# The last pair's expert tiles scattered from SBUF to places that their rows carry and then loaded, the last sum on VectorE, and another order of steps

**Profile.** How to read it: one execution, slowest core, us unless ns; L and a number is a source line. 1 busy time by engine, 2 the same in 40 slices (tenths; PEclk the granted TensorE clock), 3 DMA queues, 4 the chain that set the end, 5 groups by cost and what they waited for, 6 DMA issues and landing times.

```text
span 505.6 us, 9891 instructions
## 1 busy us (share of the span) xinstructions
PE 423.3 (84%) x2902; PEld 327.2 (65%) x2902; DVE 340.5 (67%) x814; ACT 318.4 (63%) x830; POOL 297.1 (59%) x218
## 2 busy tenths in 40 slices
PE   4469999998999999898898699989889999973440
PEld 1146565554465488777786589988889899972330
DVE  4799899999999999999799959434400020015651
ACT  3658583843593787886895488475677676644231
POOL 1167376535889773389594588844454454448650
PEclk8569999999999999999999799999999999995555
DMA  5799978985989799989977999476776878722211
GB/s 146 227 419 347 356 272 306 285 325 143 308 332 381 243 360 330 330 299 398 307 215 262 340 339 337 125 213 181 190 225 183 251 213 223 198 74 69 78 52 41
DMA packets 78946, 125.46 MB, mean 248 GB/s; under 512 B 7848, under 2 KB 51504, under 8 KB 74800
## 3 DMA queue, kind: packets, MB, share of 16 engines
q1 hardware_dynamic: 74800, 116.44, 70.2%
q0 software_dynamic: 4096, 8.40, 5.4%
HBM read 105.94 MB, written 18.87 MB: 247 GB/s over the span
## 4 chain that ended last, share of the span: by engine, by line
PE 30%; DVE 25%; issue 16%; DVEq 9%; ACT 9%; DMA 6%; SPq 2%; POOL 1%; POOLq 0%; ACTq 0%
PE out_ps L1180 9%; DVEq L467 9%; DVE u_ps L856 8%; DVE hs L865 6%; PE hid_ps L1168 5%; PE y_ps L1086 4%; DMA xt<-slots_in 3%; ACT hid_t L783 3%; PE y_ps L1144 3%; PE u_ps L1168 2%; DMA c_rep<-rows_dram 2%; ACT mix L801 1%; PE misc L1138 1%; PE misc L1130 1%; DVE mix L996 1%
## 5 line engine op out<-in xcount | busy, mean ns | idle before, releaser
L612 POOL TENSOR_TENSOR ch<-hs,c_rep 128x1024 f32<-128x1024 f32 x64 | 150.8, 2358 | 67.7 <-DVE hs L865 57.3
L865 DVE TENSOR_TENSOR_SCAN hs<-ab,u_ps 128x512 f32<-128x512 f32 x128 | 150.3, 1205 | 0.1
L735 ACT ACTIVATE ab<-dt,decay 128x512 f32<-128x512 f32 x128 | 89.3, 721 | 38.6 <-DVE hs L865 38.5
L1180 PE MATMUL out_ps<-w_f,hid_t 128*128 x736 | 99.9, 279 | 8.4 <-ACT hid_t L783 4.9
L1180 PEld LDWEIGHTS out_ps<-w_f,hid_t 128*128 128x128 f32 x736 | 89.6, 192 | 13.9 <-issue 12.7
L1144 PE MATMUL y_ps<-none 128*128 128x512 bf16 x399 | 98.2, 382 | 0.0
L628 POOL DMA_INDIRECT slots_in<-x,pos x64 | 63.9, 999 | 39.9 <-PE out_ps L1180 19.1
L783 ACT ACTIVATE hid_t<-hid_ps,w_tile 128x128 f32<-128x128 f32 x236 | 66.9, 374 | 26.8 <-PE hid_ps L1168 19.0
L856 DVE TENSOR_TENSOR u_ps<-b_rep,gx_ps 128x512 f32<-128x512 f32 x128 | 83.0, 680 | 0.9 <-DMA b_rep<-rows_dram 0.7
L1086 PE MATMUL y_ps<-ident,ch 128*128 128x128 f32 x512 | 67.8, 276 | 7.4 <-POOL ch L612 7.2
L1086 PEld LDWEIGHTS y_ps<-ident,ch 128*128 128x128 f32 x512 | 58.6, 142 | 17.7 <-POOL ch L612 13.5
(11 more groups left out here) (126 smaller groups left out, 481.0 us busy)
## 6 DMA issues: line engine op xcount, KB each, us to landing
b_rep<-rows_dram SPq DMA_DIRECT2D x64, 512.0 KB
c_rep<-rows_dram SPq DMA_DIRECT2D x32, 1024.0 KB, 5.4
w_tile<-w_rows SPq DMA_DIRECT2D x92, 258.0 KB
slots_in<-zeros SPq DMA_DIRECT2D x4, 1472.0 KB, 10.6
slots_out<-ot SPq DMA_DIRECT2D x44, 128.0 KB
xt<-slots_in SPq DMA_DIRECT2D x20, 256.0 KB
x<-x SPq DMA_DIRECT2D x8, 256.0 KB, 4.7
out<-mix SPq DMA_DIRECT2D x8, 256.0 KB
```

What stands on the lines that cost most here:

```text
L612: nc.gpsimd.tensor_tensor(ch[:, n % NCH], hs[:, n % NH], c_rep[:, r // 2, 2 * (r % 2):2 * (r % 2) + 2].rearrange("p n t -> p (n t)"), ALU. ...
L735: nc.scalar.activation(ab[:, i % NA], dt[:, b % 2], ACT.Exp, scale=decay[:, 2 * r + h:2 * r + h + 1]).then_inc(s["decayed"], 1)
L865: nc.vector.tensor_tensor_scan(hs[:, n % NH, h * T:(h + 1) * T], ab[:, i % NA], u_ps[i % NU][:], 0.0, ALU.mult, ALU.add).then_inc(s["scann ...
L1180: last = nc.tensor.matmul(out_ps[:, j * D:(j + 1) * D], hid_t[:, q % NHT, c * P:(c + 1) * P], w2_f[:, bass.ds(e * HC * D + c * D, D)], sta ...
```

**Starting point.**

- median of 3 runs: 508.01 us (505.89 to 510.18)
- the profiled execution: 507.61 us
- its span, first to last instruction: 505.6 us
- busy: PE, DVE, ACT, POOL: 423.3, 340.5, 318.4, 297.1 us
- mean granted PE clock: 0.922

**Task.**

```python
# state-space layer: xn = layernorm(layernorm(x)) * gamma + beta, 16 states per channel
dt = softplus(xn @ W_dt.T + b_dt);  A = -exp(A_log)
B_in = xn @ W_B.T;  C_in = xn @ W_C.T
h[t] = exp(dt[t] * A) * h[t-1] + dt[t] * B_in[t] * xn[t]
y[t] = sum over n of C_in[t, n] * h[t, :, n]
x = x + layernorm(y + D_param * layernorm(x))
# experts: 8 of them, 128 -> 512 -> 128, the best 2 for each row
z = layernorm(x)
p = softmax(z @ gate_w + gate_b);  values, chosen = top_k(p, 2)
out_e = relu(z @ w1[e] + b1[e]) @ w2[e] + b2[e]
x = x + layernorm(values[0] * out_chosen[0] + values[1] * out_chosen[1])
```

**Change tried.**

1. For the last group (`SENT`) each row carries one number more, its place in a DRAM tensor `yg_dram`. `x2` and `slots_in3` get a 129th column; `id_shift` (DVE) adds 1024 to it between the scatter to a row's first and to its second expert; `tile_ids` (DVE) takes it from the loaded tile as integers, with a spare place for empty slots. After `tile_keep`, POOL scatters the tile itself to those places (`tile_send`, 23 indirect transfers of 128 rows), and when all have landed SP loads each of the two sequences with two plain transfers of 256 KB (`yg_load`). The 12 stores and 16 gathers of that group go.
2. `add` moves from POOL to DVE.
3. Most urgencies in `tasks` have other numbers, `ROW_GAP` is 1.3 in place of 2.0, and so the order of steps differs on every engine.

```diff
-ROW_DMA, ROW_GAP = ("scatter", "gather"), 2.0
+ROW_DMA, ROW_GAP = ("scatter", "gather", "tile_send"), 1.3
...
-        at(1, "rows_out", b, 0, ("rows", b, 0), ("b_spread", n0 - PAIRS - 1, 0), ("spread", b - 2, NC - 1))
+        at(12.5, "rows_out", b, 0, ("rows", b, 0), ("b_spread", n0 - PAIRS - 1, 0), ("spread", b - 2, NC - 1))
...
-                at(2, "scatter", b, r, ("slots", g, 0), ("clear", g, 0))
+                at(2, "scatter", b, r, ("slots", g, 0), ("clear", g, 0), *([("id_shift", b, 0)] if g == SENT and r >= K else []))
...
+                if g == SENT:
+                    for j in range(STORES[m][2]):
+                        at(3, "tile_send", STORES[m][1] + j, 0, ("tile_keep", m, 0), ("tile_ids", LOAD_OF[STORES[m][1] + j], 0))
...
+            if g == SENT:
+                at(0.5, "yg_load", b, 0, ("weigh", END - 1, 0), *(("tile_send", q, 0) for q in range(TILE0[g], TILE0[g + 1])))
+            for r in range(TOPK * K if g != SENT else 0):
...
+            def yg_load(b, _):
+
+                for o in range(NO):
+                    sp.wait_ge(sent[o], 16 * tiles_sent(o, len(STORES)))
+                sp.wait_ge(s["weighed"], END)
+                for c in range(TOPK):
+                    row = c * SENT_ROWS + (b - FIRST[SENT]) * T
+                    sp.dma_start(yg(b)[:, K * c:K * (c + 1), :], yg_dram[row:row + T, :].rearrange("(k p) d -> p k d", p=P)
+                                 ).then_inc(gathered[b], 16)
...
+            def tile_send(q, _):
+
+                m = STORE_OF[q]
+                pool.wait_ge(s["tile_copied"], m + 1)
+                pool.wait_ge(s["dst_ready"], LOAD_OF[q] - FIRST_SENT + 1)
+                j, i = q - STORES[m][1], q - TILE0[SENT]
+                nc.gpsimd.indirect_dma_start(
+                    out=yg_dram, out_offset=bass.IndirectOffsetOnAxis(dst[:, i:i + 1], 0),
+                    in_=ot[:, m % NO, j * D:(j + 1) * D], in_offset=None).then_inc(sent[m % NO], 16)
...
+            def add(b, _):
+
+                dve.wait_ge(s["result_ready"], b + 1)
+                nc.vector.tensor_tensor(mix[:, b % NMIX], mix[:, b % NMIX], x1[:, K * b:K * (b + 1), :],
+                                        ALU.add).then_inc(s["out_ready"], 1)
...
+            def id_shift(b, _):
+
+                dve.wait_ge(scattered[b % NX2], 16 * (TOPK * K * (b // NX2) + K))
+                nc.vector.tensor_scalar(ids(b), ids(b), float(SENT_ROWS), None, ALU.add).then_inc(s["id_shifted"], 1)
+
+            def tile_ids(m, _):
+
+                g, q, n = LOADS[m]
+                dve.wait_ge(tile_loaded[m % NB], 16 * (m // NB + 1))
+                i = q - TILE0[g]
+                nc.vector.tensor_tensor(dst[:, i:i + n], xt[:, m % NB, 0:n, D], spare[:, i:i + n], ALU.min).then_inc(s["dst_ready"], 1)
```

More of the change, by code:

```diff
@@ L95 @@
 LANDING = {"weights_2": 15.0, "clear": 16.0, "rows_out": 2.0, "spread": 5.5, "b_spread": 4.0, "tile_weights": 3.5, "tile_load": 2.8,
-           "tile_store": 2.8, "store": 2.5, "scatter": 2.4, "gather": 2.4}
+           "tile_store": 2.8, "store": 2.5, "scatter": 2.4, "gather": 2.4,
+           "tile_send": 2.4, "yg_load": 3.0}
 HOP = 0.18
 WARM, WARM_UP, HEAD_WARM = 0.26, 12.0, 10
-ROW_DMA, ROW_GAP = ("scatter", "gather"), 2.0
+ROW_DMA, ROW_GAP = ("scatter", "gather", "tile_send"), 1.3
 ON = {
-    "DVE": "stats shift_all gx drive scan y_stats x1 x1_shift gate_bias gate_max softmax second starts slots mix mix_shift",
+    "DVE": "stats shift_all gx drive scan y_stats x1 x1_shift gate_bias gate_max softmax second starts slots mix mix_shift add tile_ids id_shift",
     "ACT": "scales_all norm norm_u skip_copy channels rows softplus decay y_scale x1_scale x2 gate_copy gate_exp weigh_copy "
@@ L104 @@
     "PE": "turn turn_u states delta reduce gate_turn gate_logits count weigh_turn bias_mix tile_turn tile_pick tile_up tile_down",
-    "POOL": "dt_add weigh scatter gather add",
-    "SP": "weights_2 clear rows_out b_spread spread tile_weights tile_load tile_store store",
+    "POOL": "dt_add weigh scatter gather tile_send",
+    "SP": "weights_2 clear rows_out b_spread spread tile_weights tile_load tile_store yg_load store",
 }
@@ new lines, in tasks @@
+            at(11.5, "weigh", n, 0, ("scan", n, 1), ("spread", b, n % PAIRS // 2), ("reduce", n - NCH, 0))
+            at(2, "reduce", n, 0, ("weigh", n, 0), ("skip_copy", b, 0), ("x1", b - 1, 0))
+        at(4, "y_stats", b, 0, ("reduce", n0 + PAIRS - 1, 0))
+        at(7, "y_scale", b, 0, ("y_stats", b, 0))
+        at(2, "x1", b, 0, ("y_scale", b, 0))
+        at(0.5, "x1_scale", b, 0, ("x1", b, 0))
+        at(8, "x1_shift", b, 0, ("x1_scale", b, 0))
+        at(0, "x2", b, 0, ("x1_shift", b, 0), *(("scatter", b - NX2, r) for r in range(TOPK * K)))
@@ L204, in tasks @@
                    *(("tile_store", m, 0) for m, (gg, _, _) in enumerate(STORES) if gg == g))
-            at(4, "bias_mix", b, 0, ("weigh_copy", b, 0), ("store", b - NMIX, 0), ("slots", len(GROUPS) - 1, 0),
-               *(("gather", b, r) for r in range(TOPK * K)))
+            at(3, "bias_mix", b, 0, ("weigh_copy", b, 0), ("store", b - NMIX, 0), ("slots", len(GROUPS) - 1, 0),
+               *([("yg_load", b, 0)] if g == SENT else (("gather", b, r) for r in range(TOPK * K))))
             at(2, "mix", b, 0, ("bias_mix", b, 0), ("slots", len(GROUPS) - 1, 0))
-            at(2, "mix_scale", b, 0, ("mix", b, 0))
@@ L501, in x2_sent, with tiles_sent, out_free @@
             after(eng, scattered[b % NX2], 16 * TOPK * K * (b // NX2 + 1))
+        def tiles_sent(o, last):
+            return sum(STORES[m][2] for m in SENT_STORES if m % NO == o and m <= last)
+        def out_free(eng, m):
+            if m in SENT_STORES:
+                eng.wait_ge(sent[m % NO], 16 * tiles_sent(m % NO, m))
+            else:
+                eng.wait_ge(stored[m % NO], 16 * (m // NO + 1))
         def group_stored(eng, g):
```

186 lines of the change are left out of this document (104 added, 82 removed).

**After the run.** The edit saved 5.8% of the run time.

The changed kernel takes 478.63 us (median of 4 runs, 477.24 to 480.29), the kernel before beside it 508.57 (505.89 to 510.18): a ratio of 0.942, 95% interval 0.937 to 0.947. The forecast was 469, its range 459 to 484; the value lies where the rival "the end gets shorter, the order brings nothing" had its first bound, 477.5. The range holds both, so that the number lies in it says little for the sum. The profiled execution of the changed kernel took 477.24 us, the lowest of the four, its span 475.5. I go through it by the forecast's terms, T being the end of the last `tile_down`.

What follows compares the result with a forecast made beforehand. Limits were DVE, with PE nearly full, to the last `reduce`, PE to T, then POOL. Forecast: 323.4 + 120.2 = 443.6 for T, 23.0 behind it gives 466.6, plus 2.0 above the span: 469, range 459 to 484.

Steps and rivals of the forecast that it cites:

- the end gets shorter, the order brings nothing: Rival: a new jam replaces the old, T stays at 452.5, up to 458; time 477 to 483; chance 0.22.
- The tail: From the last `tile_down` to the end: 23.0 us, where there were 53.1.
- what would show it: Signs for the profile after: one `tile_send` and no gather behind T, last `mix` at T + 13, T near 444.
- The drain: POOL's closing drain at the program's end: over at T + 10, so the 4.8 us from 500.6 to 505.4 go.
- PE from the last `reduce` to T: PE's tile products, with moved biases and turns: 120.2 us, before 125.0.
- The scan stage: Stretch up to the last `reduce`: 4 us less, that `reduce` at 323.4, between 321.4 and 330.
- the wait for `xt`: PE's 4.96 us wait for a tile load where the first group's tiles end; if gone, it covers 2 us more PE work.
- The other added pieces are small: Row-number instructions on DVE at 0.16 us each, 0.5 us at most at the start; rows of 516 instead of 512 bytes.
- ways to be wrong: POOL transfers over 1.45 us apart, `mix` 6 waiting long for `yg_load`, or a new DVE wait at a group's seam.
- Slower: Rival: POOL's 45 transfers run one after the other to landing and PE stands behind `tile_keep`; 519 us; chance 0.03.
- POOL's pace: Rival: POOL's row transfers take longer than 1.26 us each and outlast PE; at 2.0 us, 494; chance 0.08.
- The 8 us that POOL was to have to spare: From POOL's last scatter on: PE needs 65 us, POOL's 45 transfers 57 us, so some 8 us spare.

Runs made afterwards that it cites:

- early clearing: Changed kernel with the one transfer that clears the last group's rows moved in SP's order from 284 to about 110 us: 471.4 us, ratio 0.928 to the kernel before.
- the later gathers: Changed kernel with that clearing transfer moved early and POOL's first three gathers put behind the scatters: 472.4 us, ratio 0.932 to the kernel before.
- pieces: Changed kernel with the clearing of the last group's rows left at the seam but cut into six transfers: 470.7 us, ratio 0.927 to the kernel before.

**Why the prediction was right or wrong.**

**The tail: right, in mechanism and size.** 22.4 us for 23.0. Every row named under "what would show it" for the end is there but one: two sends start behind T, not one, since POOL's queue runs a step behind `tile_keep`; that cost nothing, because the mix of sequence 6 starts on DVE right behind an `add` (461.19), not behind its load.

**The drain: right.** 4.8 us were put on it in the kernel before, and the sum alone brought 7.4, the drain and the half mix of 2.14 us together with a shorter queue on POOL. In that profile POOL's drain is over at 487.7 and SP's last step starts at 497.9.

**PE from the last `reduce` to T: right.** 119.6 for 120.2.

**The scan stage: wrong by 10.1 us.** "I take 4 us less: the last `reduce` at 323.4, between 321.4 and 330" is the step that failed. 453.07 + 22.4 + 1.7 = 477.2 differs from the forecast's sum by this term (+10.1) and by -0.6, -0.6 and -0.3 in the others. The term was made of two things. That the wait for `xt` goes and DVE keeps 4 of its 5.99 us: the wait went, but where the new order runs without that one transfer of wide rows at the seam, the last `reduce` still starts at 324.7 to 331.6 (five profiles: early clearing with and without the later gathers, pieces, the order alone and with the sum), and in the order of the kernel before at 327.4 to 330.6 (three: that kernel, with the sum moved, with the clearing early). No gain of 4 us shows in that spread. What the order wins at T, 446 to 450 in place of 451 to 452.5, it wins for the most part behind the last `reduce`. And "The other added pieces are small: [...] 516 in place of 512 bytes per row": that was priced by the instructions that carry the column, where the price lay in the one transfer that writes all the rows, and in the loads behind it. With the transfer early or in pieces the last `reduce` starts at 324.7 to 328.7 in place of 333.5 to 336.5, and the time falls by 7 to 9 us (471.4 and 470.7 against 478.6 and 479.8).

**The rival that had the time.** "A new jam in place of the old one would leave T at 452.5" is what happened, by the wait for a load at a group's seam that the prediction named among its ways to be wrong. Its ground, a plan that knows no sharing of the transfer engines, is half of the truth. The jam is not in the searched order alone: with it and rows of 512 bytes PE waits 0.5 to 2.7 us at a time for weights at that seam (2.1 and 5.6 us in all), with the old order and wide rows 6.63 at once. And its name is wrong. The order brings 14 to 15 us to the changed kernel (493.8 to 478.6 or 479.8), by mixes that move ahead of T; the forecast used this in its tail without giving it a price. The measured time lies in the forecast's own spread as well (464 to 480), at its upper end, but the term that failed does not lie in its own bounds (333.5, for 321.4 to 330): the spread of the sum was wide enough to hold the loss.

**Slower, and POOL's pace: not met, but near.** POOL's transfers start mostly 1.26 to 1.30 us apart (a few up to 1.8). The 8 us that POOL was to have to spare are not there at the end: from 404.6 us to its last send it runs 39 transfers and waits for nothing between them. What the spacing in the plan decides shows where it is 2.0: 522.7 us.

**What each part is worth** depends on the others. The sum: 7.4 us alone, 4.8 on top of the order (489.1 to 484.3), 9 to 10 with order and sends. The sends: 4.5 to 5.7 with order and sum (12.7 won behind T, 7 lost ahead of it), and nothing that can be measured with the order while the sum is on GpSimd (489.1 and 488.9). The best version here is the changed kernel with the clearing early or in pieces, 471.4 and 470.7 us: 1.5 to 1.9% under the changed kernel by the ratios.

**Open.** Whether the rows are slow because they start anywhere or because of four bytes beyond 512 was not tried (rows spaced at a multiple of 512 bytes would tell), nor the column by itself in a kernel without sends. The new urgencies with the old spacing of 2.0 were not run in the kernel before, so how the 18 us divide between the two is not shown beyond the 6.4 us that the spacing alone brought.

**What to carry to other kernels.**

Price a wider row at the largest transfer that uses it, and then ask what is queued behind that transfer: here 0.8% more bytes went with one transfer 1.2 to 1.4 times as long at a quiet place and 1.4 to 1.8 times at the seam, and what hung on it took back more than half of what the sends had won behind T. A large transfer with time to spare belongs into a quiet stretch or into pieces as large as its neighbours. Where a last stage is bounded by one engine, count how much of its work the order lets run before the stage ahead is over: that, and not the end of the stage ahead, was most of what the search brought.

**What the hardware showed unexpectedly.**

GpSimd's closing drain ends 7.0 to 7.7 us behind its last instruction, be that a sum (before, 498.2 to 505.4; sum on GpSimd, 478.4 to 486.0) or a row transfer (changed, 455.6 to 463.2; old urgencies, 454.6 to 462.3; order and sum, 469.7 to 476.7), and it ends the program when nothing else lasts longer.

An instruction of DVE with two inputs in SBUF can stand behind one of POOL's for the whole of it. `gx` takes 0.66 to 0.70 us with none of POOL's products beside it; wherever it overlaps one (82 times in the 14 profiles), it ends 0.55 to 0.57 us behind it, however long that takes. In the changed kernel it took 3.16, to 289.55, while POOL's product ran from 286.63 to 288.98, though its own record starts 0.24 us ahead of the product's:

```profile
286.39 3.16 DVE L904 TENSOR_TENSOR gx_ps<-dt,xa 128x512 f32<-128x512 f32 x1
```
